# Combining expert results: early loads into resident tiles, and every third tile weighed by TensorE

## The chip, the cores and the metric

One Trainium2 chip, one of its cores. The metric is the device time of one execution in microseconds (us). The kernel before takes 4654.45 us, the median of three runs (4652.49 to 4657.18).

## The reference, cut to what matters

Two layers of a relational graph network on 6250 nodes of 256 features give `x2`. A graph-attention layer then gives each node four scores, the two best of which become gate weights `g`, and four small feed-forward experts are summed with these gates. The end of it, on which the change works, is this:

```python
topk_s, topk_i = jax.lax.top_k(scores, TOP_K)
w = jax.nn.softmax(topk_s, axis=-1)
out = jnp.zeros_like(x)
for ei in range(NUM_EXPERTS):                      # 4 experts
    g = jnp.where(topk_i == ei, w, 0.0).sum(-1)
    hh = jax.nn.gelu(x @ W1[ei] + b1[ei], approximate=False)
    out = out + g[..., None] * (hh @ W2[ei] + b2[ei])
...
x = x + ffn(layernorm(x))                          # x is x2 here
```

## The kernel before

Nodes are padded to 6272 and cut into 49 tiles (`NT`) of 128 rows, one node a partition. The program is written by hand for five engines with semaphores; a block (`nc.Block`) holds one stream for each engine, and ends when all five have finished theirs. The order within a stream is the order of the code.

Long before its end the kernel has put the experts' results, not yet weighed, in device memory as `y_d` (for each node 4 x 256 numbers, 512 KB a tile) and the node rows as `x2_d` (128 KB a tile). Both are complete when the following three stages begin, which are the last of the program:

- `gat_join` (from line 1546) joins runs of sorted edges. GpSimd issues 49 indirect gathers into `j_tot` (line 1685). Meanwhile VectorE works through seven chunks of `bounds_gat` (lines 1616 to 1618) with TensorE (line 1664); SyncE loads the chunks into two buffers `j_bounds` (line 1680). When all 49 gathers are in, VectorE goes on at line 1630.
- `gat_gates` turns the sums into gates, nearly all of it a chain of VectorE instructions. SyncE loads three small vectors for it (line 1704).
- `combine` (from line 1775) computes `acc = x2 + sum over x of gates[:, n, x] * y[:, x, :]`. It has four slots, each with one `o_y` and one `o_acc` buffer. SyncE loads both for a tile when VectorE has finished the tile four before it and the store of that tile has landed (lines 1802 to 1805). VectorE does four dependent multiply-adds for a tile (line 1816). ScalarE issues the store (line 1827). The first four tiles and the last one are written out, the others run in a hardware loop.

Of the kernel before, what the change touches and what calls it, by code (L numbers as in the profile page):

```python
# [14 lines left out]
F32 = mybir.dt.float32  # L15
BF16 = mybir.dt.bfloat16
I32 = mybir.dt.int32
ALU = mybir.AluOpType
# [54 lines left out]
def build(nc, a, out):  # L73
    ctx = ExitStack()
    with ctx:
# [1467 lines left out]
        def gat_join(srt, exs, sums20):  # L1543
# [4 lines left out]
            with phase() as sc:  # L1548
# [18 lines left out]
                with nc.Block() as block:  # L1567
# [99 lines left out]
                    @block.scalar  # L1667
                    def _(e):
                        e.wait_ge(d, mark["fades"])
                        nc.scalar.activation(fades[:, :, :], fades[:, :, :], ACT.Exp).then_inc(faded, 1)  # L1670
                        e.wait_ge(d, mark["z3"])
                        nc.scalar.activation(z3[:, :, :, :], z3[:, :, :, :], ACT.Exp).then_inc(weighed, 1)

                    @block.sync
                    def _(e):
                        for c in range(CHUNKS):
                            k = c % 2
                            if c >= 2:
                                e.wait_ge(d, mark["cross", c - 2])
                            e.dma_start(bounds[k][:, :, :], bounds_gat[:, c * C * P:(c + 1) * C * P].unsqueeze(0).to_broadcast([P, 2, C * P])).then_inc(bounds_in[k], 16)  # L1680
# [9 lines left out]
        def gat_gates(tot, exs):  # L1690
            with phase() as sc:
# [8 lines left out]
                with nc.Block() as block:  # L1700
                    @block.sync
                    def _(e):
                        for n in vec:
                            e.dma_start(vec[n][:, :], a[f"L0_ffn_{n}"].unsqueeze(0).to_broadcast([P, C16])).then_inc(vec_in, 16)
                        e.wait_ge(vec_in, 48)

# [57 lines left out]
                    @block.scalar  # L1764
                    def _(e):
                        e.wait_ge(d, mark["score"])
                        nc.scalar.activation(score[:, :, :], score[:, :, :], ACT.Exp).then_inc(e2_done, 1)
# [7 lines left out]
        def combine():  # L1775
            SLOTS = 4

            def over_slots(eng, body):

                for k in range(SLOTS):  # L1780
                    body(0, k)
                with eng.Fori(1, NT // SLOTS) as i:  # L1782
                    for k in range(SLOTS):
                        body(i, k)
                for k in range(NT % SLOTS):
                    body(NT // SLOTS, k)

            with phase() as sc:
                y = [sb(f"o_y{k}", [P, EXPERTS, D], F32, sc) for k in range(SLOTS)]
                acc = [sb(f"o_acc{k}", [P, D], F32, sc) for k in range(SLOTS)]  # L1790
                step, held = sem("o_step"), sem("o_held")
                tile_in = [sem(f"o_tile_in{k}") for k in range(SLOTS)]
                out_kept = [sem(f"o_out_kept{k}") for k in range(SLOTS)]
                with nc.Block() as block:
                    @block.sync
                    def _(e):
                        def body(i, k):
                            n = SLOTS * i + k
                            if later(i):
                                e.wait_ge(step, (n - SLOTS + 1) * EXPERTS)  # L1800
                                e.sem_inc(held, 1)  # L1801
                                e.wait_ge(out_kept[k], 16 * i)
                                e.sem_inc(held, 1)  # L1803
                            e.dma_start(y[k][:, :, :], y_d[bass.ds(n * P, P), :, :]).then_inc(tile_in[k], 16)  # L1804
                            e.dma_start(acc[k][:, :], x2_d[bass.ds(n * P, P), :]).then_inc(tile_in[k], 16)  # L1805
                        over_slots(e, body)

                    @block.vector
                    def _(e):
                        def body(i, k):  # L1810
                            n = SLOTS * i + k
                            st = Steps(e, step, n, EXPERTS)
                            e.wait_ge(tile_in[k], 32 * (i + 1))
                            for x in range(EXPERTS):
                                st.wait()
                                st(nc.vector.scalar_tensor_tensor(out=acc[k][:, :], in0=y[k][:, x, :], scalar=gates[:, bass.ds(n, 1), x],  # L1816
                                                                  in1=acc[k][:, :], op0=ALU.mult, op1=ALU.add))
                        over_slots(e, body)

                    @block.scalar  # L1820
                    def _(e):
                        def body(i, k):
                            n = SLOTS * i + k
                            rows = P if not isinstance(n, int) or n < NT - 1 else N - n * P
                            e.wait_ge(step, (n + 1) * EXPERTS)
                            e.sem_inc(held, 1)  # L1826
                            e.dma_start(out[bass.ds(n * P, rows), :], acc[k][0:rows, :]).then_inc(out_kept[k], 16)  # L1827
                        over_slots(e, body)
# [48 lines left out]
```

## Time and profile before

| what | us |
|---|---|
| median of 3 runs | 4654.45 |
| the profiled execution, its own time | 4659.72 |
| its span | 4657.8 |
| `gat_join`, first instruction to the last on VectorE | 4397.3 to 4471.2 |
| `gat_gates`, the same | 4472.1 to 4504.6 |
| `combine`, first load issued to the last multiply-add's end | 4505.5 to 4652.9 |

The span runs from the first instruction to the last; it is 1.9 us shorter than the time of the same execution. Engines are PE (TensorE, with PEld for its weight loads), DVE (VectorE), ACT (ScalarE), POOL (GpSimd) and SP (SyncE); a name with a q, such as SPq, is an engine's sequencer, which issues DMAs. The granted clock of TensorE is given as a share of 2.4 GHz. The DMA share is the mean busy share of 16 DMA engines. "Idle before" is the time for which an engine stood still ahead of a group of instructions, and behind the arrow stands what released it. The time a DMA takes "to landing" runs from its issue to the arrival of its data.

### The profile page before, as it was taken

What the parts mean: (1) busy time and instruction counts of PE and PEld (TensorE: products, weight loads), DVE (VectorE), ACT (ScalarE), POOL (GpSimd) and SP (SyncE); (2) the same over time, 40 slices, a digit from 0 to 9 for tenths busy, and PEclk for the clock granted to TensorE, in tenths of its full rate; (3) what the DMA queues carried; (4) which work ended last, traced back from release to release, by engine and by line L of the source; (5) the groups of instructions that cost most, each with busy time, mean ns of one, the idle gap of its engine ahead of it and who ended that gap; (6) DMA issues with size and microseconds to landing.
All of it is one profiled execution on the core that took longest, in us unless ns stands there. A gap on an engine that the chain in (4) does not pass through costs nothing. (4 is left out here: it accounts for less than half of the span.)

```text
span 4657.8 us, 63528 instructions
## 1 busy us (share of the span) xinstructions
PE 3688.3 (79%) x17474; PEld 3019.9 (65%) x17474; DVE 2259.8 (49%) x5524; ACT 763.8 (16%) x1361; POOL 3277.3 (70%) x3276
## 2 busy tenths in 40 slices
PE   3799999999998899999999998588899999200100
PEld 2678888888887688888888887366677677200100
DVE  6855455454553556665656555465500522212346
ACT  0122222111100222221111000122222333100000
POOL 2577777777775777777777775577777777777530
PEclk8999999999999999999999999799999999655555
DMA  6366665555543666665655554411212222111227
GB/s 205 114 202 211 211 203 195 191 182 175 183 154 122 204 207 212 206 205 188 198 188 177 168 161 130 105 31 31 42 41 45 80 60 68 40 17 23 68 94 248
DMA packets 286832, 649.99 MB, mean 140 GB/s; under 512 B 80083, under 2 KB 176116, under 8 KB 261277
## 3 DMA queue, kind: packets, MB, share of 16 engines
q0 software_dynamic: 131024, 271.43, 21.7%
q1 hardware_dynamic: 124625, 238.11, 15.6%
q10 hardware_dynamic: 30860, 136.47, 7.5%
q8 instruction: 163, 2.67, 0.2%
q14 instruction: 160, 1.31, 0.1%
HBM read 467.45 MB, written 186.31 MB: 140 GB/s over the span
## 5 line engine op out<-in xcount | busy, mean ns | idle before, releaser
L925 POOL DMA_INDIRECT e_got<-h_d,src_t x1960 | 1982.7, 1012 | 596.9 <-issue 432.2
L1016 PE MATMUL e_psA<-e_by_node,e_got 128*128 128x256 f32 x7840 | 1768.2, 382 | 67.0 <-SPq L1113 61.3
L1016 PEld LDWEIGHTS e_psA<-e_by_node,e_got 128*128 128x128 f32 x7840 | 1478.2, 191 | 272.1 <-issue 85.6
L1383 POOL DMA_INDIRECT rec<-gat_table,srt x1024 | 1053.3, 1029 | 344.6 <-issue 311.8
L875 DVE SCALAR_TENSOR_TENSOR e_by_node<-iota_row,rel_t,coef 128x256 f32<-128x256 f32 x1960 | 900.1, 482 | 346.7 <-PE e_psA L1016 333.6
L985 PE MATMUL e_psX<-basis,e_sums 128*128 128x256 f32 x3136 | 697.5, 381 | 16.2 <-DMA e_sums<-sums_d 16.2
L985 PEld LDWEIGHTS e_psX<-basis,e_sums 128*128 128x128 f32 x3136 | 600.5, 192 | 139.2 <-issue 45.8
L1052 ACT ACTIVATE e_stage<-e_psA 128x512 f32<-128x512 f32 x392 | 234.0, 597 | 2238.6 <-PE e_psA L1016 2238.6
L813 DVE TENSOR_TENSOR e_rooted_rows<-e_psX,e_bias 128x256 f32<-128x256 f32 x98 | 41.6, 425 | 797.6 <-PE e_psX L985 797.6
L1461 PE MATMUL f_psU<-f_xT,f_w 128*128 128x256 f32 (+1 forms) x1600 | 391.2, 391 | 47.1 <-ACT f_xT L1501 46.7
L1476 PE MATMUL f_psY<-f_w,f_hid 128*128 128x256 f32 x1568 | 391.0, 393 | 0.0
L1461 PEld LDWEIGHTS f_psU<-f_xT,f_w 128*128 128x128 f32 x1600 | 297.6, 196 | 89.5 <-ACT f_xT L1501 52.8
L1476 PEld LDWEIGHTS f_psY<-f_w,f_hid 128*128 128x128 f32 x1568 | 282.5, 190 | 94.7 <-issue 64.9
L1652 PE MATMUL j_psR<-ident,j_cols 128*20 128x128 f32 x4 | 1.0, 413 | 402.4 <-DVE j_chained L1590 402.4
L1652 PEld LDWEIGHTS j_psR<-ident,j_cols 128*20 128x20 f32 x4 | 0.4, 121 | 403.0 <-DVE j_chained L1590 402.8
L517 DVE TENSOR_TENSOR gat_eq_lo<-gat_lo,iota_row 128x512 bf16<-128x512 f32 x256 | 176.8, 691 | 173.8 <-PE gat_ps L531 173.8
L1055 ACT ACTIVATE e_psA<-e_zeros 128x512 f32<-128x512 f32 x392 | 235.9, 602 | 12.3
L1510 ACT ACTIVATE f_hid<-f_psU,f_b 128x256 f32<-128x256 f32 (+1 forms) x400 | 186.6, 469 | 253.0 <-PE f_psU L1461 251.8
L981 PE MATMUL e_psX<-wide,e_hT 128*128 128x512 f32 x392 | 188.2, 603 | 0.5 <-DVE e_hT L803 0.5
L1327 DVE TENSOR_TENSOR s_peak<-rec,s_fill 128x256 f32<-128x256 f32 x16 | 6.7, 421 | 319.8 <-DMA rec<-gat_table,srt 319.8
L1518 ACT ACTIVATE f_y<-f_psY 128x512 f32<-128x512 f32 (+1 forms) x100 | 58.8, 588 | 471.8 <-PE f_psY L1476 471.8
L1474 PE MATMUL f_psY<-f_b,ones 1*128 1x256 f32 x392 | 136.2, 427 | 0.0
(352 smaller groups left out, 2299.4 us busy)
## 6 DMA issues: line engine op xcount, KB each, us to landing
sums_d<-e_stage ACTq DMA_DIRECT2D x98, 1024.0 KB
e_sums<-sums_d SPq DMA_DIRECT2D x98, 1024.0 KB, 6.3
e_got<-h_d,src_t POOLq DMA_INDIRECT x1960, 2.9
o_y<-y_d SPq DMA_DIRECT2D x49, 512.0 KB, 4.0
y_d<-f_y ACTq DMA_DIRECT2D x24, 1024.0 KB
rec<-gat_table,srt POOLq DMA_INDIRECT x1024, 2.4
e_own<-h_d SPq DMA_DIRECT2D x98, 128.0 KB
run_d<-rec SPq DMA_DIRECT2D x16, 768.0 KB
```

The lines of the kernel that those rows point to most:

```text
L517: v.tensor_tensor(self.eq_lo[j][:, :, :], self.lo[:, at].unsqueeze(2).to_broadcast([P, G, P]), iota_row[:, :].unsqueeze(1).to_broadcast([P ...
L875: v.scalar_tensor_tensor(out=by_node[s % MADE][:, :, :], in0=iota_row[:, 0:WS].unsqueeze(1).to_broadcast([P, BASES, WS]), scalar=rel_t[:, ...
L925: e.indirect_dma_start(out=got[:, j, :], out_offset=None, in_=h_d[l][:, :], in_offset=bass.IndirectOffsetOnAxis(ap=src_t[:, s:s + 1], axis ...
L981: nc.tensor.matmul(psX[:, :], hT[j][:, c, :], wide[:, c, :], start=(c == 0), stop=False)
L985: m = nc.tensor.matmul(psX[:, 0:D], sums[j][:, c, b, :], basis[:, c, b, :], start=False, stop=(b == BASES - 1 and c == 1))
L1016: m = nc.tensor.matmul(psA[:, bass.ds(places[s % 4] + c * (CELL // 2), CELL // 2)], got[:, j, c * P:(c + 1) * P], by_node[s % MADE][:, :, ...
L1052: nc.scalar.activation(stage[n % 2][:, :, :, k, :].rearrange("p c b w -> p (c b) w"), psA[:, bank * CELL:(bank + 1) * CELL].rearrange("p ( ...
L1055: nc.scalar.activation(psA[:, bank * CELL:(bank + 1) * CELL].rearrange("p (h c) -> p h c", h=2), zeros[:, :].unsqueeze(1).to_broadcast([P, ...
L1383: e.indirect_dma_start(out=rec[:, n, 0:REC], out_offset=None, in_=gat_table[:, :], in_offset=bass.IndirectOffsetOnAxis(ap=srt[:, n, 0:1], ...
L1461: t = nc.tensor.matmul(psU[u % 3][:, 0:cols], w1[:, x, c, f * P:(f + 1) * P], xT[:, c, 0:cols], start=(c == 0), stop=(c == 1))
L1476: t = nc.tensor.matmul(psY[x % 2][:, j, :], hid[x % 2][:, f, j * P:(j + 1) * P], w2[:, x, f, :], start=False, stop=(f == FC - 1))
L1510: nc.scalar.activation(hid[x % 2][:, f, 0:cols], psU[u % 3][:, 0:cols], ACT.Gelu, bias=b1[:, x, f:f + 1]).then_inc(hidden, 1)
```

## The change

Three things are different.

- Buffers. `combine` has room for the node rows of all 49 tiles (`o_acc`), and 21 tiles of expert results (19 of its own and the two arrays `gat_lo` and `gat_hi`, which nothing uses any more then). A tile `n` from 21 on takes the place of tile `n - 21`. A store is never waited for but at the very end.
- Loads. SyncE issues the load of all node rows (7 sets of 7 tiles) and of the first 21 tiles of `y_d` at the start of `gat_join`. The loads that SyncE had in `gat_join` and `gat_gates` move to ScalarE's stream. In `combine` SyncE loads the other 28 tiles, each once its place is free.
- Arithmetic. Tiles are taken in threes, nothing is a loop. VectorE does the first two of a three as before, but alternates between them. The third is done by TensorE: ScalarE makes four diagonal matrices of gates (the identity matrix times the gate of each partition), TensorE multiplies `y` with them and sums in PSUM, and VectorE adds the sum to the node rows. Two sets of diagonal matrices and two PSUM banks alternate. VectorE adds the mixed tile of a three after its multiply-adds of the next three. The last tile, 48, is done by VectorE alone.

```diff
-        def gat_join(srt, exs, sums20):
+        def gat_join(srt, exs, sums20, held):
...
                     @block.scalar
                     def _(e):
-                        e.wait_ge(d, mark["fades"])
-                        nc.scalar.activation(fades[:, :, :], fades[:, :, :], ACT.Exp).then_inc(faded, 1)
-                        e.wait_ge(d, mark["z3"])
-                        nc.scalar.activation(z3[:, :, :, :], z3[:, :, :, :], ACT.Exp).then_inc(weighed, 1)
-
-                    @block.sync
-                    def _(e):
-                        for c in range(CHUNKS):
+                        def load_bounds(c):
                             k = c % 2
                             if c >= 2:
                                 e.wait_ge(d, mark["cross", c - 2])
                             e.dma_start(bounds[k][:, :, :], bounds_gat[:, c * C * P:(c + 1) * C * P].unsqueeze(0).to_broadcast([P, 2, C * P])).then_inc(bounds_in[k], 16)
+                        load_bounds(0)
+                        load_bounds(1)
+                        e.wait_ge(d, mark["fades"])
+                        nc.scalar.activation(fades[:, :, :], fades[:, :, :], ACT.Exp).then_inc(faded, 1)
+                        for c in range(2, CHUNKS):
+                            load_bounds(c)
+                        e.wait_ge(d, mark["z3"])
+                        nc.scalar.activation(z3[:, :, :, :], z3[:, :, :, :], ACT.Exp).then_inc(weighed, 1)
+
+                    @block.sync
+                    def _(e):
+                        load_early(e, held)
...
+        KEPT, SETS = 21, 7
...
+        def load_y(e, held, n):
+            y, _, y_in, _ = held
+            e.dma_start(y[n % KEPT][:, 0:EXPERTS, :], y_d[n * P:(n + 1) * P, :, :]).then_inc(y_in[n % KEPT], 16)
+
+        def load_set(e, held, g):
+            _, acc, _, acc_in = held
+            t0, t1 = g * NT // SETS, (g + 1) * NT // SETS
+            e.dma_start(acc[:, t0:t1, :], x2_d[t0 * P:t1 * P, :].rearrange("(t p) c -> p t c", p=P)).then_inc(acc_in[g], 16)
+
+        def load_early(e, held):
+
+            for g in range(SETS):
+                load_set(e, held, g)
+                for n in range(g * KEPT // SETS, (g + 1) * KEPT // SETS):
+                    load_y(e, held, n)
...
+        def combine(held):
...
+                    @block.vector
+                    def _(e):
+                        st = Steps(e, step, 0, 9999)
+
+                        def add_mixed(i):
+                            n = by_pe[i]
+                            e.wait_ge(mixed, i + 1)
+                            e.wait_ge(acc_in[n // PER_SET], 16)
+                            st(nc.vector.tensor_tensor(acc[:, n, :], acc[:, n, :], ps[i % 2][:, 0:D], ALU.add))
+                            mark["added", n, EXPERTS - 1] = st.k
+                        for i, three in enumerate(threes):
+                            for x in range(EXPERTS):
+                                for n in three[0:2]:
+                                    if x == 0:
+                                        e.wait_ge(y_in[n % KEPT], 16 * (n // KEPT + 1))
+                                        e.wait_ge(acc_in[n // PER_SET], 16)
+                                    else:
+                                        e.wait_ge(step, mark["added", n, x - 1])
+                                    st(nc.vector.scalar_tensor_tensor(out=acc[:, n, :], in0=y[n % KEPT][:, x, :], scalar=gates[:, n, x:x + 1],
+                                                                      in1=acc[:, n, :], op0=ALU.mult, op1=ALU.add))
+                                    mark["added", n, x] = st.k
+                            if i:
+                                add_mixed(i - 1)
...
+                    @block.tensor
+                    def _(e):
+                        for i, n in enumerate(by_pe):
+                            e.wait_ge(spread_gates, i + 1)
+                            e.wait_ge(y_in[n % KEPT], 16 * (n // KEPT + 1))
+                            if i >= 2:
+                                e.wait_ge(step, mark["added", by_pe[i - 2], EXPERTS - 1])
+                            for x in range(EXPERTS):
+                                m = nc.tensor.matmul(ps[i % 2][:, 0:D], diag[i % 2][:, x, :], y[n % KEPT][:, x, :], start=(x == 0), stop=(x == EXPERTS - 1))
+                            m.then_inc(mixed, 1)
+
                     @block.sync
                     def _(e):
...
+                        for n in range(KEPT, NT):
+                            e.wait_ge(step, mark["added", n - KEPT, EXPERTS - 1])
+                            load_y(e, held, n)
+
+                    @block.scalar
+                    def _(e):
+                        def spread_out(i):
+                            if i >= 2:
+                                e.wait_ge(mixed, i - 1)
                             for x in range(EXPERTS):
...
+                                m = nc.scalar.activation(diag[i % 2][:, x, :], ident[:, :], ACT.Copy, scale=gates[:, by_pe[i], x:x + 1])
+                            m.then_inc(spread_gates, 1)
+                        for n in range(NT):
+                            rows = P if n < NT - 1 else N - n * P
+                            if n % 3 == 0 and n // 3 < len(by_pe):
+                                spread_out(n // 3)
+                            e.wait_ge(step, mark["added", n, EXPERTS - 1])
+                            e.dma_start(out[n * P:n * P + rows, :], acc[0:rows, n, :]).then_inc(out_kept, 16)
+                        e.wait_ge(out_kept, 16 * NT)
```

SyncE's stream from `gat_join` to the end of `gat_gates`, before and then in the changed kernel (`o_acc` are the node rows, `x_d` is `x2_d` as the listing shortens names, `gat_lo` and `gat_hi` serve as tiles 19 and 20):

```order
L1674 UNCONDITIONAL_BRANCH
L1680 DMA j_bounds<-bounds_gat 128x2x896 x7
L1567 UNCONDITIONAL_BRANCH
L1701 UNCONDITIONAL_BRANCH
L1704 DMA q_v_b_gat<-in_L_ffn_b_gat 128x16
```

```order
L1683 UNCONDITIONAL_BRANCH
L1794 DMA o_acc<-x_d 128x7x256
L1789 DMA o_y<-y_d 128x1024 x3
...
L1794 DMA o_acc<-x_d 128x7x256
L1789 DMA o_y<-y_d 128x1024
L1789 DMA gat_lo<-y_d 128x1024
L1789 DMA gat_hi<-y_d 128x1024
L1567 UNCONDITIONAL_BRANCH
```

Seven loads of bounds have left SyncE, and 28 loads of what `combine` needs stand there now, in seven rounds of one set of node rows and three tiles of expert results.

ScalarE's stream from `gat_join` into `combine`, as the difference between the two kernels (`o_diag` are the diagonal matrices; the group of four and three rows repeats 16 times):

```order
-L1670 ACTIVATE j_fades<-j_fades 20x256
-L1672 ACTIVATE j_z<-j_z 128x588
+L1673 DMA j_bounds<-bounds_gat 128x2x896 x2
+L1677 ACTIVATE j_fades<-j_fades 20x256
+L1673 DMA j_bounds<-bounds_gat 128x2x896 x5
+L1681 ACTIVATE j_z<-j_z 128x588
...
-L1827 DMA out<-o_acc 128x256 x4
...
+L1863 ACTIVATE o_diag<-ident,gates 128x128 x4
+L1870 DMA out<-o_acc 128x256 x3
```

In `combine` ScalarE now alternates between four diagonal matrices and the stores of three tiles, and each store waits for its tile before the next diagonal matrices are begun.

VectorE's stream at the start of `combine`, before and then in the changed kernel:

```order
L1808 UNCONDITIONAL_BRANCH
L1816 SCALAR_TENSOR_TENSOR o_acc<-o_y,gates,o_acc 128x256 x16
L1782 UNCONDITIONAL_BRANCH
L1782 ISA
L1816 ISA
```

```order
L1815 UNCONDITIONAL_BRANCH
L1833 SCALAR_TENSOR_TENSOR o_acc<-o_y,gates,o_acc 128x256 x16
L1823 TENSOR_TENSOR o_acc<-o_acc,o_ps 128x256
L1833 SCALAR_TENSOR_TENSOR o_acc<-o_y,gates,o_acc 128x256 x8
L1823 TENSOR_TENSOR o_acc<-o_acc,o_ps 128x256
```

The first 16 multiply-adds are those of two threes; from then on one addition of a mixed tile (from PSUM, `o_ps`) stands behind every eight.

## Rows read from the trace of the kernel before

**Rows 1.** Page: the span, and the chain that ended last, by line.
```profile
span 4657.8 us, 63528 instructions
...
DMA o_acc<-x_d 1%; DMA out<-o_acc 1%; DVE o_acc L1816 1%; SPq L1804 0%; DVEq L1816 0%; SPq L1805 0%; ACTq L1827 0%; SPq L1803 0%; ACTq L1826 0%; DVEq L1782 0%; SPq L1782 0%; SPq L1800 0%; SPq L1801 0%; DVEq L66 0%
```

**Rows 2.** Waits from 4393 on: who waited for whom, total, times, longest.
```profile
SPq L1803 <- DMA out<-o_acc: 72.2, 31, 5.1
...
DVE o_acc L1816 <- DMA o_acc<-x_d: 35.9, 34, 4.8
DVE j_z L1630 <- DMA j_tot<-run_d,gat_last_i: 26.0, 1, 26.0
```

**Rows 3.** Timeline of gates' end and combine: start, length, what [idle before].
```profile
4504.25 0.36 DVE L1762 TENSOR_TENSOR gates<-q_score,q_best 128x196 f32<-128x196 f32 x1
4505.51 0.33 SPq L1804 DMA_DIRECT2D o_y<-y_d  x1
4509.41 2.05 DVE L1816 SCALAR_TENSOR_TENSOR o_acc<-o_y,gates,o_acc 128x256 f32<-128x256 f32 x4 [4.80 <-DMA o_acc<-x_d]
4511.58 141.95 ACTq L1827 DMA_DIRECT2D out<-o_acc  x49
4648.54 4.39 DVE L1816 SCALAR_TENSOR_TENSOR o_acc<-o_y,gates,o_acc 128x256 f32<-128x256 f32 x8 [1.68 <-DMA o_acc<-x_d]
```

**Rows 4.** Windows: length, busy time (instructions) per engine, PEclk, DMA share, GB/s.
```profile
85.00:90.00 5.00, 3.29 (x16) 3.30 (x17) 1.65 (x5) 0.00 (x0) 0.00 (x0) 0.50 1.03 356
4405.00:4437.00 32.00, 22.07 (x98) 21.37 (x98) 22.76 (x31) 0.00 (x0) 24.99 (x24) 0.50 0.50 154
4550.00:4650.00 100.00, 0.00 (x0) 0.00 (x0) 64.50 (x135) 0.00 (x0) 0.00 (x0) 0.50 0.83 266
```

**Rows 5.** DMA queues, 4508 to 4655: packets, MB, share of 16 engines.
```profile
q1 hardware_dynamic: 14013, 31.71, 67.1%
q10 hardware_dynamic: 6955, 6.34, 12.5%
```

**Rows 6.** DMA of `gat_join`, 4398 to 4430: queues, then issues with median us to landing.
```profile
q1 hardware_dynamic: 1904, 6.42, 60.4%
q0 software_dynamic: 735, 0.28, 6.1%
...
j_bounds<-bounds_gat SPq DMA_DIRECT2D x6, 896.0 KB, 5.2
j_tot<-run_d,gat_last_i POOLq DMA_INDIRECT x24, 4.1
```

**Rows 7.** The gathers of `gat_join`: durations in ns, landing, and the last of them.
```profile
L1685 POOL DMA_INDIRECT j_tot<-run_d,gat_last_i x49: 940/944/1581, 4397.9 to 4461.1; - x49
...
DMA to landing us min/median/max: 2.2/2.4/6.8
```

**Rows 8.** VectorE, back to back: page's group (mean ns), timeline near 1008, 1023.
```profile
L875 DVE SCALAR_TENSOR_TENSOR e_by_node<-iota_row,rel_t,coef 128x256 f32<-128x256 f32 x1960 | 900.1, 482 | 346.7 <-PE e_psA L1016 333.6
...
1008.14 0.42 DVE L813 TENSOR_TENSOR e_rooted_rows<-e_psX,e_bias 128x256 f32<-128x256 f32 x1 [8.14 <-PE e_psX L985]
1010.26 1.82 DVE L875 SCALAR_TENSOR_TENSOR e_by_node<-iota_row,rel_t,coef 128x256 f32<-128x256 f32 x4
1023.51 0.87 DVE L875 SCALAR_TENSOR_TENSOR e_by_node<-iota_row,rel_t,coef 128x256 f32<-128x256 f32 x2
```

**Rows 9.** ScalarE: a group by form, then timeline near 3937.
```profile
L1510 ACT ACTIVATE f_hid<-f_psU,f_b 128x128 f32<-128x128 f32 x16 | 5.9, 367 | 2.0 <-PE f_psU L1461 0.9
...
3937.60 0.42 ACT L1532 ACTIVATE rec<-rec 128x256 f32<-128x256 f32 x1
3937.93 0.40 ACT L1533 ACTIVATE s_fade<-s_fade 128x256 f32<-128x256 f32 x1
```

**Rows 10.** TensorE: timeline at the low clock, then at the full one.
```profile
86.71 3.67 PE L432 MATMUL p_ps<-ident,coef 128*128 128x128 f32 x16 [31.81 <-DVE gat_hi L326]
1034.05 6.21 PE L1016 MATMUL e_psA<-e_by_node,e_got 128*128 128x256 f32 x28
```

More of the change, by code:

```diff
@@ L1668, in _ @@
                     def _(e):
+                        def load_bounds(c):
+                            k = c % 2
+                            if c >= 2:
+                                e.wait_ge(d, mark["cross", c - 2])
+                            e.dma_start(bounds[k][:, :, :], bounds_gat[:, c * C * P:(c + 1) * C * P].unsqueeze(0).to_broadcast([P, 2, C * P])).then_inc(bounds_in[k], 16)
+                        load_bounds(0)
+                        load_bounds(1)
                         e.wait_ge(d, mark["fades"])
                         nc.scalar.activation(fades[:, :, :], fades[:, :, :], ACT.Exp).then_inc(faded, 1)
+                        for c in range(2, CHUNKS):
+                            load_bounds(c)
                         e.wait_ge(d, mark["z3"])
@@ L1675, in _ @@
                     def _(e):
-                        for c in range(CHUNKS):
[L1677 to L1680, printed above, removed]
+                        load_early(e, held)
                     @block.gpsimd
@@ L1765, in _ @@
                     def _(e):
+                        for n in vec:
+                            e.dma_start(vec[n][:, :], a[f"L0_ffn_{n}"].unsqueeze(0).to_broadcast([P, C16])).then_inc(vec_in, 16)
                         e.wait_ge(d, mark["score"])
@@ L1772, in _ @@
                         e.tensor_tensor(rs[:, :], var[:, :], minus_half[:, :].to_broadcast([P, NT]), ALU.pow).then_inc(rooted, 1)
[L1775 to L1786, printed above, removed]
-            with phase() as sc:
[L1789 to L1793, printed above, removed]
-                with nc.Block() as block:
+        KEPT, SETS = 21, 7
@@ new lines, in hold_tiles @@
+        def hold_tiles(sc):
+            y = [sb(f"o_y{k}", [P, EXPERTS, D], F32, sc) for k in range(KEPT - 2)]
+            y += [t[:, :].rearrange("p (x c) -> p x c", x=EXPERTS) for t in (gat_lo, gat_hi)]
+            acc = sb("o_acc", [P, NT, D], F32, sc)
+            y_in = [sem(f"o_y_in{k}") for k in range(KEPT)]
+            acc_in = [sem(f"o_acc_in{g}") for g in range(SETS)]
+            return y, acc, y_in, acc_in
+        def load_y(e, held, n):
+            y, _, y_in, _ = held
+            e.dma_start(y[n % KEPT][:, 0:EXPERTS, :], y_d[n * P:(n + 1) * P, :, :]).then_inc(y_in[n % KEPT], 16)
@@ new lines, in load_set @@
+        def load_set(e, held, g):
[8 more added lines that the diff above has]
+        def combine(held):
+            y, acc, y_in, acc_in = held
+            PER_SET = NT // SETS
+            threes = [[n for n in range(i, i + 3) if n < NT] for i in range(0, NT, 3)]
+            by_pe = [three[2] for three in threes if len(three) == 3]
+            with phase() as sc:
+                diag = [sb(f"o_diag{j}", [P, EXPERTS, P], F32, sc) for j in range(2)]
+                ps = [sc.enter_context(nc.psum_tensor(f"o_ps{j}", [P, 512], F32)) for j in range(2)]
+                step, out_kept, spread_gates, mixed = sem("o_step"), sem("o_out_kept"), sem("o_spread_gates"), sem("o_mixed")
+                mark = {}
+                with nc.Block() as block:
+                    @block.vector
[20 more added lines that the diff above has]
+                                add_mixed(i - 1)
+                        assert len(by_pe) == len(threes) - 1
+                    @block.tensor
[8 more added lines that the diff above has]
+                            m.then_inc(mixed, 1)
@@ L1795, in _ @@
                     @block.sync
                     def _(e):
[L1797 to L1818, printed above, removed]
+                        for n in range(KEPT, NT):
+                            e.wait_ge(step, mark["added", n - KEPT, EXPERTS - 1])
+                            load_y(e, held, n)
@@ L1820, in _ @@
                     @block.scalar
                     def _(e):
[L1822 to L1828, printed above, removed]
@@ L1854, in build @@
                 exs, sums20 = sb("exs", [P, NT, HEADS], F32, gs), sb("sums20", [P, NT, REC], F32, gs)
-                gat_join(srt, exs, sums20)
+                held = hold_tiles(gs)
+                gat_join(srt, exs, sums20, held)
                 gat_gates(sums20, exs)
-            combine()
+                combine(held)
 def kernel(**inputs):
```

6 lines of the change are left out of this document (1 added, 5 removed).

## The prediction

> **What bounds the kernel now.** I read the chain of waits on the page first: the work that ended last is a cycle of a load of node rows, VectorE's multiply-adds and a store [rows 1]. The list of waits tells why it is a cycle: SyncE stood 72.2 us waiting for stores before it could load again, and VectorE 35.9 us for node rows [rows 2]. The timeline gives the length: the gates end at 4504.25 + 0.36 = 4504.6, the first load is issued at 4505.5, the first multiply-add starts at 4509.4 after 4.8 us of waiting, and the last ends at 4648.54 + 4.39 = 4652.9, 4.9 us before the end of the span [rows 3]. So `combine` takes 147.4 us to that point and a tail of 4.9. No resource is full there: in 4550 to 4650 VectorE is busy 64.5 of 100 us and the DMA engines 0.83 [rows 4]. What bounds it is a round trip over four slots, with a DMA share near its end.
>
> In `gat_join`, ahead of it, POOL issues 49 gathers from 4397.9 to 4461.1 [rows 7], and VectorE had nothing else to do for the last 26.0 us of that [rows 2]. The DMA engines are hardly used, 6.42 MB of bounds and gathers of 0.28 MB in 32 us [rows 6] and nearly nothing after. That is the room into which the change puts 17.4 MB.
>
> **The change part by part.**
>
> *The early loads.* 21 tiles of 0.524 MB and 49 of 0.131 make 11.0 + 6.4 = 17.4 MB. The SP queue moved 31.71 MB in 67.1% of 147 us, so 321 GB/s with the engines full, and the ACT queue 6.34 MB in 12.5%, so 345 [rows 5]. The early loads are 54 us of all engines, the seven bounds (6.4 MB in 60.4% of 32 us [rows 6]) 19, the gathers 2 for each 24 [rows 6], so 4: 77 us, from 4397 to about 4475. The gates end at 4504.6, so all is there when `combine` starts. What it can cost is in `gat_join`. VectorE's chunks need bounds that now share with SyncE's loads; a load took 5.2 us to land [rows 6], twice that would add 5 us to each of three pairs of chunks and some 5 at the start, 20 us in all, and the 26.0 us of waiting covers it. The gathers are not covered. While bounds were moving they landed in 4.1 us, else in 2.4 (at most 6.8), and POOL's issue kept its pace of (4461.1 - 4397.9) / 48 = 1.32 us [rows 6, 7]. So only the last one's landing counts: 1.7 us later by the medians, 4.4 by the largest, nothing if the loads are through. I take +2, bounds 0 and +10 (a queue of gathers that builds up). The vectors of `gat_gates` are three small loads, needed 7 us after their issue: nothing.
>
> *The start.* VectorE need not wait for its first loads: it starts about 1 us behind the gates, at 4505.6, instead of 4509.4.
>
> *VectorE's work.* A dependent multiply-add had a pitch of 2.05 / 4 = 0.51 us [rows 3]. Alternating between two tiles makes neighbours independent. Four such instructions without a wait between took 1.82 us and two took 0.87 [rows 8]; with 0.48 for one (the mean of the group [rows 8]) that is a pitch of 0.45 or 0.39. I take 0.43; the bounds are 0.39 and 0.51. The addition from PSUM is the 0.42 of L813 [rows 8]. A three costs VectorE 8 x 0.43 + 0.45 = 3.9 us (3.5 to 4.6), where the loop took 147.4 x 3 / 49 = 9.0.
>
> *The round over three engines.* This is the new wait. ScalarE issues the store of tile 3i+2 before it makes the diagonal matrices for the next three, and that store waits until VectorE has added the mixed tile, which stands behind the following eight multiply-adds. So from one addition to the next: to ScalarE 0.12 (VectorE ends at 4509.41 + 2.05, the store is issued at 4511.58 [rows 3]); one DMA issue, about 0.35 + 0.04; four ACTIVATEs of 128 x 128. One such with an operand for each partition took 0.367, and two in a row started 0.33 apart where one lasted 0.42 [rows 9], so a pitch of 0.27 and 3 x 0.27 + 0.37 = 1.18. Then 0.1 to TensorE. Its price depends on the clock: 16 products of 128 columns, 2048 in all, took 3.67 us at a granted clock of 0.50, which is 1.2 GHz [rows 4, 10]. Four of 256 are half of that, 1.9, with a first weight load 2.1. At 2.4 GHz 28 such took 6.21 us, 0.22 apiece [rows 10], so four with load and drain are 1.05. In `gat_join` TensorE was busy 22 us of 32 and the clock stayed at 0.50 [rows 4]; in `combine` it would work 2 us in each 4.4. I take 2.1. To VectorE 0.03, the addition 0.42. Sum: 0.12 + 0.39 + 1.18 + 0.1 + 2.1 + 0.03 + 0.42 = 4.35 us. That is more than VectorE's 3.9, so this round sets the pace and VectorE waits some 0.45 us in each.
>
> The Trainium skill prices the same ACTIVATEs ("ScalarE: Activation LUTs", "What ACT_TABLE_LOAD costs"): 186 ns and 0.833 ns an element, 93 more for an operand of a value per partition, with neighbours overlapping by 93. An estimate from that page is 0.386 for one and 1.27 for four, a round of 4.44 and 1.4 us more in all; the trace's 0.367 for the same shape decides.
>
> *The DMAs in `combine`.* 28 tiles and 49 stores are left: 14.7 MB at 321 GB/s is 46 us, 6.4 MB at 345 is 19, together 65 us with the engines full, 77 at the 0.83 seen. Early on demand outruns this (3 x 0.655 = 1.97 MB for each 4.35 us), but a load has 21 tiles, seven rounds or 30 us, until it is used. The last tile's load would land at 4507 + 63 = 4570, or 4507 + 75 = 4582; it is wanted at 4576. I count nothing for it, and keep the second for a rival.
>
> *The sum.* VectorE starts at 4505.6, does 16 multiply-adds (6.9) and the first addition (0.45): 4512.9. Then 15 rounds of 4.35, 65.3: 4578.2. The tail was 4.9 and now has a second store issued behind the first, 0.4: 4583.5. With +2 from `gat_join` 4585.5, against 4657.8: a span 72.3 us shorter. The profiled execution took 4659.72 and would take 4587.4; the median of the runs is 5.3 us below it, so 4654.45 - 72.3 = 4582.
>
> **The rivals.**
>
> *TensorE's clock rises, VectorE paces.* For it: the work is dense enough to be near the cases where the clock rose. Against: 22 us of 32 at 0.50. The round would be 3.3, below VectorE's 3.9: 15 x 0.45 = 6.8 less, 4575.
>
> *DMA paces the end.* If the share does not pass 0.83, the last load lands at 4582; four dependent multiply-adds and the tail of 5.3 end at 4590, and the join's +2 gives 4592, 6.5 us later than my sum: 4589. For it: writes and reads mixed never gave more there. Against: 356 GB/s at a share of 1.03 [rows 4], and 21 open slots instead of four.
>
> *The early loads hold up `gat_join`.* A backlog of gathers, or bounds so late that the 26 us are used up, costs some 10 us instead of 2: 4590. For it: 77 us of DMA work begin at once where the gathers need 65.
>
> *Slower.* If each gather takes its turn behind what SyncE has queued and POOL is held back by it, the pitch rises above 1.32 us for all 49. The gain of 74 us without the join's term is gone at 74 / 49 = 1.5 us more each, a pitch of 2.8. At the landing time of 4.1 us as a pitch it would be 136 us, so 4654 - 74 + 136 = 4716. [...] 
>
> *The change doesn't do what it says.* Should the early loads be held back until `combine`, 38.5 MB would be moved there, 117 us with the engines full: about 29 us less than before, 4625.
>
> **How the numbers follow.** The forecast has 0.49, the clock's rise 0.15, DMA pacing 0.14, the held-up join 0.17, slower 0.03, no early loads 0.02. The predicted time is 4582. The low end is the clock's rise with a VectorE pitch of 0.39 and no cost in the join: 3.6 for a three, 4571, and I go to 4570. The high end is the held-up join and DMA pacing together, 8 + 7 us, and VectorE at 0.51, whose 4.6 would pace the round, 3.8 more: 4601, so 4602. Beyond lie the last two cases and a remainder. A measurement tells 0.2%, 9 us, from no change. All cases but one lie far beyond that: faster 0.96, same 0.01, slower 0.03.
>
> **What would show it.** In the profile of the changed kernel: the first multiply-add within 2 us of the gates, without a DMA wait; the additions from PSUM 4.3 to 4.4 us apart, VectorE idle 0.4 to 0.5 us ahead of each and released by TensorE; four products in about 2 us at a clock of 0.50; the last gather's issue at 4461 as before and VectorE's next step within 5 us of it; a DMA share above 0.9 in the first 50 us of `combine`. The prediction is wrong if VectorE waits for `o_y`, if the additions are further apart than 5 us, or if POOL's pitch in `gat_join` moves.

## The result and the profile after

The changed kernel took 4611.39 us (median of 4, 4600.53 to 4616.89), the kernel before 4653.47 on the same chip: a ratio of 0.9907, 95% interval 0.9887 to 0.9927. A second measurement of the same two kernels on another chip, told below, gave 0.9882 (0.9867 to 0.9898). It is faster, as forecast, but by 42 to 54 us and not by 72. The predicted 4582 and its range, 4570 to 4602, both lie below it.

The page of the changed kernel: its first line, and the chain of work that ended last, by line:

```profile
span 4609.3 us, 62941 instructions
...
PE o_ps L1848 1%; DVE o_acc L1833 1%; ACT o_diag L1863 0%; ACTq L1870 0%; DVE o_acc L1823 0%; DVEq L1830 0%
```

The DMAs that stood first in the chain of before [rows 1] are gone. What is left is the cycle that the prediction drew: a store's issue on ScalarE, the diagonals, TensorE, VectorE. The waits from the join on (engine and line, whom it waited for, total, times, longest):

```profile
PE o_ps L1848 <- ACT o_diag L1863: 97.9, 16, 62.6
ACT o_diag L1863 <- DVE o_acc L1833: 68.2, 15, 6.0
...
DVE o_acc L1823 <- PE o_ps L1848: 32.7, 15, 2.8
```

SyncE's 72.2 us for stores and VectorE's 35.9 for node rows [rows 2] have given way to 32.7 us in which VectorE waits for the mixed tile, 2.2 us in each of 15 rounds. 0.45 was forecast. One whole round, in the changed kernel's timeline (start, length, engine, line, [idle before <- what ended it]):

```profile
4558.25 0.42 DVE L1823 TENSOR_TENSOR o_acc<-o_acc,o_ps 128x256 f32<-128x256 f32 x1 [2.42 <-PE o_ps L1848]
4558.59 3.25 DVE L1833 SCALAR_TENSOR_TENSOR o_acc<-o_y,gates,o_acc 128x256 f32<-128x256 f32 x8
...
4558.71 0.36 ACTq L1870 DMA_DIRECT2D out<-o_acc  x1
4559.11 0.40 ACT L1863 ACTIVATE o_diag<-ident,gates 128x128 f32<-128x128 f32 x1 [4.73 <-DVE o_acc L1833]
...
4559.72 0.68 ACT L1863 ACTIVATE o_diag<-ident,gates 128x128 f32<-128x128 f32 x2
...
4560.45 3.46 PE L1848 MATMUL o_ps<-o_y,o_diag 128*128 128x256 f32 x8 [2.23 <-ACT o_diag L1863]
4563.94 0.42 DVE L1823 TENSOR_TENSOR o_acc<-o_acc,o_ps 128x256 f32<-128x256 f32 x1 [2.10 <-PE o_ps L1848]
```

Read it down. The addition ends at 4558.67, and the store is issued at 4558.71 for 0.36. The four ACTIVATEs run from 4559.11 to 4560.40, 1.29. TensorE starts at 4560.45 and takes 3.46, and the next addition starts at 4563.94. From addition to addition that is 5.69 us, where 4.35 was forecast, and one row makes the difference: TensorE was given 2.1. Its row says **x8**, and the program has four products for each tile. The row of the PSUM tile `o_ps`, over the whole combine (count, shortest/median/longest in ns):

```profile
L1848 PE MATMUL o_ps<-o_y,o_diag x112: 379/634/796, 4512.8 to 4602.5; 128*128 128x256 f32 x112
```

With 16 more that read `gat_hi` there are 128 records for 16 tiles of four products, so 64 products: each float32 product leaves two records.

The start of the combine in the timeline: the gates, the first two threes, the first addition.

```profile
4510.18 0.36 DVE L1761 TENSOR_TENSOR gates<-q_score,q_best 128x196 f32<-128x196 f32 x1
4511.57 6.42 DVE L1833 SCALAR_TENSOR_TENSOR o_acc<-o_y,gates,o_acc 128x256 f32<-128x256 f32 x16 [1.03 <-PEq L97]
4517.91 0.42 DVE L1823 TENSOR_TENSOR o_acc<-o_acc,o_ps 128x256 f32<-128x256 f32 x1
```

VectorE starts 1.03 us behind the gates, against 4.8 in before [rows 3], and waits for no load. The windows of the changed kernel (length, busy time and instructions of PE, PEld, DVE, ACT, POOL, granted clock, DMA share, GB/s): the join with the early loads, the rest up to the gates, and the combine:

```profile
4403.00:4466.00 63.00, 23.45 (x104) 22.04 (x104) 28.52 (x54) 0.41 (x1) 47.96 (x48) 0.50 1.02 382
4466.00:4510.00 44.00, 0.00 (x0) 0.00 (x0) 28.11 (x61) 1.06 (x2) 9.72 (x3) 0.50 0.03 10
4511.00:4604.00 93.00, 55.08 (x128) 37.50 (x128) 59.26 (x148) 20.44 (x64) 0.00 (x0) 0.61 0.64 225
```

The early loads fill the DMA engines, share 1.02, until the last gather is issued at 4466.9, and are through by about 4467. In the combine VectorE is busy 59 of 93 us.

### The profile page after: what moved, and what is told of

Same layout as the page of the kernel before. It is cut to its first block and busy times, and to the rows that moved or that the text cites. A ratio compares the mean times of both kernels' runs of the same rounds, so it can differ in the third digit from the quotient of the medians.

```text
span 4609.3 us, 62941 instructions
## 1 busy us (share of the span) xinstructions
PE 3757.3 (82%) x17602; PEld 3060.0 (66%) x17602; DVE 2225.0 (48%) x5476; ACT 784.9 (17%) x1425; POOL 3275.5 (71%) x3276
## 3 DMA queue, kind: packets, MB, share of 16 engines
q1 hardware_dynamic: 121617, 231.66, 15.1%
q14 instruction: 162, 1.33, 0.1%
```

## Where the error lies

The span came out 23.8 us longer than my sum (4609.3 against 4585.5), in four parts.

| part | forecast | measured | difference |
|---|---|---|---|
| start of the join (same code ahead of it) | 4397.3 | 4403.1 | +5.8 |
| start of the join to end of the gates | 109.4 (107.35 and 2) | 107.5 | -1.9 |
| end of the gates to the last addition's end | 73.6 | 93.05 | +19.5 |
| to the end of the span | 5.3 | 5.7 | +0.4 |

The first part is no effect of the change: over the eleven profiles of this study, all with the same code ahead of the join, its start lay between 4390.0 and 4406.0. Comparisons below therefore go from the start of the join on, where before took 260.5 us and the changed kernel 206.2. The third part is the rounds: 15 took 4603.17 - 4517.91 = 85.3 us, 5.68 each, where 65.3 were forecast; the first two threes gave 0.6 back. The median is off by 29.4 us, 5.6 more than the span, because before's profiled execution lay 5.3 above its median and that of the changed kernel 0.3 below.

## The experiments

The theory after the result: the round is the right mechanism and TensorE's term in it is mis-sized by a factor of two, since I read records as products. The rivals: the clock, or the DMA engines, or ScalarE's place in the round. Each run gives its whole time, its ratio to before, and its own profile from the start of the join on.

### Half the products

PE multiplies two of the four experts of its tiles; the others are left out of those tiles' output.

```diff
-                            for x in range(EXPERTS):
-                                m = nc.tensor.matmul(..., start=(x == 0), stop=(x == EXPERTS - 1))
+                            for x in range(2):
+                                m = nc.tensor.matmul(..., start=(x == 0), stop=(x == 1))
```

> TensorE multiplies only two of the four experts of each third tile (the output of these tiles lacks the other two); ScalarE still makes four matrices. Theory (each product of float32 goes through TensorE as two passes of 0.43 us at the low clock, eight for a tile, and they stand on the round): four passes less, 1.5 to 1.8 us less a round at either mix of clocks, the additions about 4.1 us apart instead of 5.72, 24 us less, near 4587. Rival (the time on the round is ScalarE's or the semaphores'): under 5 us less.

4585.03 us, ratio 0.9844 (0.9828 to 0.9861), 186.9 us from the join on. Its timeline:

```profile
4541.71 2.08 PE L1848 MATMUL o_ps<-o_y,o_diag 128*128 128x256 f32 x4 [2.23 <-ACT o_diag L1863]
4543.83 0.42 DVE L1823 TENSOR_TENSOR o_acc<-o_acc,o_ps 128x256 f32<-128x256 f32 x1 [0.72 <-PE o_ps L1848]
```

Two products, four records, 2.08 us, at a granted clock of 0.50 from 4510 to 4570. The additions are 4.28 to 4.31 us apart, once 4.59, 4.31 in the mean. This is the round of the prediction (4.35, with 2.1 for TensorE). The price of a record and the way the terms add up were right, and the other terms were off by 0.1 at most and cancel. The number of records was half of the real one. The expectation was missed a little: 1.37 us less a round and not 1.5 to 1.8, because the changed kernel's clock was in part above 0.50 and this one's was not. In the changed kernel, a tile whose four products fell wholly into the low clock, and the window around it:

```profile
4537.13 3.78 PE L1848 MATMUL o_ps<-o_y,o_diag 128*128 128x256 f32 x8 [2.23 <-ACT o_diag L1863]
```

```profile
4535.00:4541.00 6.00, 3.78 (x8) 2.52 (x8) 3.58 (x10) 1.28 (x4) 0.00 (x0) 0.50 1.03 371
```

Four products take 3.78 us and two take 2.08, so 0.85 for each more, and the rounds with 3.78 are 6.0 us long.

### The diagonals one round earlier

The ACTIVATEs are made ahead of the store that they stood behind.

```diff
+                        spread_out(0)
                         for n in range(NT):
...
-                            if n % 3 == 0 and n // 3 < len(by_pe):
-                                spread_out(n // 3)
+                            if n % 3 == 2 and n // 3 + 1 < len(by_pe):
+                                spread_out(n // 3 + 1)
```

> ScalarE makes the diagonal matrices of the next three before it waits for the store of the tile that TensorE mixes; nothing else differs. Theory (the round over ScalarE, TensorE and VectorE sets the pace, 5.72 us a three): the round is gone, VectorE's own 8 x 0.397 + 0.43 = 3.6 us a three sets the pace or TensorE's 3.8, VectorE no longer waits ahead of the additions, 15 x 2 = about 30 us less than the changed kernel, near 4580. Rival 1 (DMA sets the pace once the round is gone, 21.1 MB at 350 GB/s are 60 us): 4585 to 4590, with VectorE waiting for expert results. Rival 2 (VectorE waits for something else than this round): no difference, 4611.

4574.63 us, ratio 0.9814 (0.9797 to 0.983), 177.1 us from the join on. Timeline, where it runs evenly:

```profile
4539.27 0.40 DVE L1823 TENSOR_TENSOR o_acc<-o_acc,o_ps 128x256 f32<-128x256 f32 x1
4539.60 3.24 DVE L1833 SCALAR_TENSOR_TENSOR o_acc<-o_y,gates,o_acc 128x256 f32<-128x256 f32 x8
...
4539.70 1.33 ACTq L1871 DMA_DIRECT2D out<-o_acc  x3
...
4542.41 1.99 PE L1848 MATMUL o_ps<-o_y,o_diag 128*128 128x256 f32 x8 [1.49 <-ACT o_diag L1863]
4542.76 0.40 DVE L1823 TENSOR_TENSOR o_acc<-o_acc,o_ps 128x256 f32<-128x256 f32 x1
...
4558.30 4.41 ACTq L1871 DMA_DIRECT2D out<-o_acc  x3
...
4567.60 0.42 DVE L1823 TENSOR_TENSOR o_acc<-o_acc,o_ps 128x256 f32<-128x256 f32 x1 [2.67 <-PE o_ps L1848]
```

and its window over eight such rounds:

```profile
4522.00:4550.00 28.00, 15.10 (x62) 10.74 (x61) 28.00 (x73) 10.25 (x32) 0.00 (x0) 1.00 1.02 397
```

The round through ScalarE and TensorE is off the path: 3.50 from addition to addition, VectorE busy 28.00 of 28. Twice near the end VectorE still waits, 3.7 us in all. Ahead of the second wait ScalarE's queue took 4.41 us over three store issues, where three took 1.33 earlier in the same run, and the diagonals stood behind them. No load was waited for, so the rival (DMA sets the pace) is out.

### No TensorE at all

Pairs of tiles instead of threes; VectorE does all of it.

```diff
-            by_pe = [three[2] for three in threes if len(three) == 3]
+            threes = [[n for n in range(i, i + 2) if n < NT] for i in range(0, NT, 2)]
+            by_pe = []
...
-                            if i:
-                                add_mixed(i - 1)
-                        assert len(by_pe) == len(threes) - 1
```

> Buffers and early loads as in the changed kernel, but VectorE does all 49 tiles, two at a time in alternation; TensorE and the diagonal matrices are gone. Theory: 196 multiply-adds at 0.397 are 78 us from 4511.6 to 4590, where the changed kernel's three-way round ends at 4604: 14 us less than the changed kernel, near 4597, so TensorE's part costs more than it gives. Rival (TensorE's third relieves VectorE, as meant): slower than the changed kernel, and DMA is no limit in either.

4589.92 us, ratio 0.9848 (0.9832 to 0.9864), 192.4 us from the join on. Its window:

```profile
4505.00:4584.00 79.00, 0.00 (x0) 0.00 (x0) 77.87 (x197) 0.00 (x0) 0.00 (x0) 0.50 0.69 264
```

196 multiply-adds in 78.05 us, a pitch of 0.40: VectorE never waits. So as it is written, giving a third of the tiles to TensorE costs 206.2 - 192.4 = 14 us. What makes the changed kernel faster than before is the loads, the alternation of tiles and the freedom from the four slots together, and not TensorE; of these three only the loads were tried alone (below). With the diagonals made early TensorE's third does gain: 192.4 - 177.1 = 15 us.

### The clock kept up

Eight products of the identity with itself behind each of PE's tiles, into a bank of their own that nobody reads.

```diff
                             m.then_inc(mixed, 1)
+                            for _ in range(8):
+                                nc.tensor.matmul(fill[:, 0:P], ident[:, :], ident[:, :], start=True, stop=True)
```

> The changed kernel, with eight products of the identity matrix with itself (128 columns each, into a bank of their own) behind each of TensorE's tiles, in the time in which it waits. The round over three engines stays. Theory (the granted clock falls in these waits, and the eight passes take 3.0 to 3.8 us because of it): the clock is 1.0 in combining, the eight passes take 2.0 as in the kernel with early diagonal matrices, the round 4.2 instead of 5.72, about 22 us less than the changed kernel. Rival (the fillers do not keep the clock up, or stand in the way of the next tile): within 5 us of the changed kernel or slower.

4580.38 us, ratio 0.9825 (0.9809 to 0.9841), 184.7 us from the join on. Timeline and, under it, the window:

```profile
4540.73 1.99 PE L1849 MATMUL o_ps<-o_y,o_diag 128*128 128x256 f32 x8 [0.45 <-ACT o_diag L1866]
...
4542.56 1.95 PE L1852 MATMUL o_fill<-ident 128*128 128x128 f32 x16
4542.76 0.42 DVE L1824 TENSOR_TENSOR o_acc<-o_acc,o_ps 128x256 f32<-128x256 f32 x1 [0.64 <-PE o_ps L1849]
```

```profile
4515.00:4576.00 61.00, 54.52 (x344) 48.78 (x345) 50.38 (x126) 17.93 (x57) 0.00 (x0) 1.00 0.83 320
```

Again eight fillers leave sixteen records. The granted clock is 1.00 (2.4 GHz) and the eight records of the real products take 1.99 us instead of 3.0 to 3.8. VectorE's wait for them falls from 32.7 us to 10.9, and the path from the join on from 206.2 to 184.7. Work that nobody needs made the kernel 21.5 us shorter, and 7.7 shorter than the one without TensorE. In the changed kernel TensorE stands at 0.61 on average: the clock rose, but only in parts of the combine. That the round, 4.23, comes near the forecast 4.35 is chance: the forecast had half of the records at the low clock, this run has all of them at twice that clock.

### The loads not early

`load_early` moved from the join to the start of SyncE's part of the combine, once in the changed kernel, once together with the early diagonals.

```diff
-                    @block.sync
-                    def _(e):
-                        load_early(e, held)
...
                     def _(e):
+                        load_early(e, held)
                         for n in range(KEPT, NT):
```

> The changed kernel, but the loads of node rows and of the first 21 tiles are issued at the start of the combining stage and not of the join. Theory (the early loads moved 17.4 MB out of the way at no cost in the join): 38.5 MB at 350 GB/s are 110 us from 4505, the end near 4625 to 4630, 15 to 20 us slower than the changed kernel. Rival (the round of 5.72 us hides the loads even then): under 5 us slower, since 92 us of rounds are not far from 110.

> The kernel with early diagonal matrices, but node rows and the first 21 tiles are loaded at the start of the combining stage. Theory (early loads were worth only 11 us in the changed kernel because its round hid the loads; without the round the DMAs set the pace): 38.5 MB at 400 GB/s are 96 us, the stage ends about 105 us behind the gates as with late loads and the round (111), so 30 to 40 us slower than the kernel with early diagonal matrices. Rival (early loads have a worth of their own, such as in the order of transfers): the same 11 us.

With the changed kernel's round: 4621.51 us, 0.9919 (0.9902 to 0.9935), 224.0 us from the join on. With early diagonals: 4608.38, 0.989 (0.9874 to 0.9907), 211.6 us. VectorE's waits from the end of the gates on, of the first:

```profile
DVE o_acc L1830 <- DMA o_y<-y_d: 28.3, 14, 7.3
DVE o_acc L1820 <- PE o_ps L1845: 21.0, 10, 3.6
```

and of the second:

```profile
DVE o_acc L1830 <- DMA o_y<-y_d: 36.4, 22, 7.3
```

Early loading is worth 224.0 - 206.2 = 17.8 us in the changed kernel (the second expectation had 11) and 211.6 - 177.1 = 34.5 once the round is gone. The prediction's case of no early loads was 4625, 43 us above its forecast: near the 4621.51 measured, though made up otherwise, of DMA time alone and with no slow round in it. With late loads the DMA engines are full (share 1.01 to 1.05, 383 to 404 GB/s, over the first 54 to 60 us of the combine) and take part of the time that the round would take anyway.

### Two rounds ahead

```diff
+                        spread_out(0)
+                        spread_out(1)
                         for n in range(NT):
...
+                            if n % 3 == 2 and n // 3 + 2 < len(by_pe):
+                                spread_out(n // 3 + 2)
```

> Diagonal matrices made two threes ahead instead of one. In the kernel with one ahead VectorE ran at 3.5 us a three until ScalarE was held up in issuing stores (4.4 us for three) while the DMA engines were full, and two additions then waited 3.7 us for TensorE. Theory (that hold-up made the matrices late): the two waits go, 4 to 6 us less than with one ahead. Rival (the last tiles' loads are late anyway): no difference, VectorE waits for expert results instead.

4569.99 us, ratio 0.9802 (0.9786 to 0.9819), 173.4 us from the join on. Its window, then its timeline near the end:

```profile
4515.00:4570.00 55.00, 34.56 (x125) 25.77 (x123) 54.37 (x140) 17.90 (x56) 0.00 (x0) 0.88 1.00 377
```

```profile
4555.11 4.02 ACTq L1872 DMA_DIRECT2D out<-o_acc  x1
...
4560.23 0.40 DVE L1823 TENSOR_TENSOR o_acc<-o_acc,o_ps 128x256 f32<-128x256 f32 x1
...
4564.32 0.42 DVE L1823 TENSOR_TENSOR o_acc<-o_acc,o_ps 128x256 f32<-128x256 f32 x1 [0.53 <-PE o_ps L1848]
```

A single store issue stands 4.02 us in ScalarE's queue, and the additions behind it still come on time: the second set of diagonals was made already. VectorE waits 0.5 us for TensorE in the whole combine, and is busy 54.37 of 55. From the join on it is 3.7 us less than with one ahead, just under the 4 to 6 expected.

### Both again, on one chip

> The changed kernel itself, once more. From the start of the join to the end its profile was 54.3 us shorter than before's, while the medians differed by 42 and the ratio's interval ended at 52. Theory (the stages ahead of the join, which are the same code, start the join anywhere between 4390 and 4406 us in the eight profiles so far, and the first timing drew late ones): the ratio is near 0.9883, which is 54 us, and the profile from the join on is again 206 us long. Rival (something in the changed kernel makes the stages ahead of it 6 to 11 us slower): the ratio is again 0.9907 and the join starts late again.

> The kernel with diagonal matrices two threes ahead, once more, beside the changed kernel on the same chip. From the join on it was 173.4 us long against 206.2: it should take 33 us less than the changed kernel, a ratio to before near 0.9813 by the stage times (0.9802 measured).

The changed kernel again: 4609.64 us beside 4663.52 of before, ratio 0.9882 (0.9867 to 0.9898), 206.9 us from the join on. Two rounds ahead again: 4579.19, 0.9819 (0.9806 to 0.9833), 172.8. From the join on both repeat to within 0.7 us; the ratios of one kernel differ between chips by up to 0.0025, some 12 us, which fits the changing start of the join. On this chip the best version is 30 us ahead of the changed kernel (34 from the join on, 33 expected) and 84 ahead of before.

All from the start of the join on, in us:

| kernel | to the end | addition to addition, mean of 15 | VectorE waits for TensorE |
|---|---|---|---|
| before | 260.5 | | |
| changed | 206.2, 206.9 | 5.68, 5.73 | 32.7, 33.4 |
| loads not early | 224.0 | | 21.0 |
| no TensorE | 192.4 | | |
| half the products | 186.9 | 4.31 | 12.1 |
| clock kept up | 184.7 | 4.23 | 10.9 |
| diagonals early, loads not | 211.6 | | 0 |
| diagonals early | 177.1 | 3.50 where it does not wait | 3.7 |
| diagonals two ahead | 173.4, 172.8 | 3.50 where it does not wait | 0.5 |

## Why the prediction was wrong, step by step

*TensorE's term of the round: the step that failed.* I wrote that "16 products of 128 columns, 2048 in all, took 3.67 us" and that "four of 256 are half of that". The 16 are records, and eight products: the row [rows 10] counts records. Four products of 256 columns are eight records, as many columns as in that row, so 3.67 and not 1.9. The round by that row is 0.12 + 0.39 + 1.18 + 0.1 + 3.67 + 0.03 + 0.42 = 5.91, against a measured 5.68 with a clock that was partly above 0.50, and against 6.0 in the rounds at 0.50. The prediction's own sign of being wrong, additions more than 5 us apart, is what the trace shows. The evidence was in my own rows. The join makes one `j_ps` product for each of 49 tiles, and its window has 98 TensorE instructions [rows 4]. The Trainium skill ("FP8 and Floating Point Precision", "TensorE Precision Notes") has the reason: true float32 goes through the array in four passes. As an estimate from that page of the Trainium skill, with one column a cycle in each pass, a product of 256 columns is 4 x 256 cycles, 0.85 us at 1.2 GHz, and four are 3.4. The trace agrees: at 0.50 each product more took 0.85 us (2.08 for two, 3.78 for four), and the other 0.4 comes once for each group. By that estimate the round would have been 5.65 and the span near 4605.

*The mechanism of the round: right.* VectorE is released by TensorE 15 times, ScalarE's store stands between the addition and the diagonals, and half the products give the forecast round to within 0.04 us in the mean.

*The other terms of the round: right to 0.1 each.* Measured, with the forecast in brackets: start of ScalarE 0.04 (0.12), store issue with its gap 0.40 (0.39), ScalarE to TensorE 0.05 (0.1), TensorE to VectorE 0.03 (0.03), addition 0.42 (0.42). The 0.1 and the 0.03 stood on no row of the prediction. The four ACTIVATEs took 1.28 to 1.29, not 1.18. Here the Trainium skill's estimate (1.27 for four, "ScalarE: Activation LUTs", "What ACT_TABLE_LOAD costs") was nearer than my row: the median of the 64 is 0.387 us, the 0.367 of [rows 9] was of another operation. It is 0.1 us a round, 1.6 in all.

*VectorE's pitch: right, a little high.* 16 multiply-adds in 6.42 us is 0.396, near the bound of 0.39 (0.43 taken), and 3.5 for a three, not 3.9. It only shows where the round is gone.

*The start: right.* 1.03 us behind the gates, forecast about 1.

*The early loads: right in direction, dearer in the forecast than here.* Loads, bounds and gathers took about 64 us instead of 77, from 4403 to 4467, since the engines moved 382 GB/s where I used 321. VectorE waited 14.0 us for bounds (5.3 before), which came off its wait for the last gather, 17.4 instead of the 26.0 of [rows 2]: 8.6 us of that slack used, not 20. The wait for bounds in before, then in the changed kernel:

```profile
DVE j_below L1616 <- DMA j_bounds<-bounds_gat: 5.3, 3, 2.2
```

```profile
DVE j_below L1616 <- DMA j_bounds<-bounds_gat: 14.0, 6, 3.8
```

The end of the join in the changed kernel's timeline:

```profile
4466.87 0.94 POOL L1690 DMA_INDIRECT j_tot<-run_d,gat_last_i  x1 [0.30 <-issue]
4469.31 0.36 DVE L1630 TENSOR_TENSOR j_z<-j_tot,j_pen_n 128x196 f32<-128x196 f32 x1 [17.38 <-DMA j_tot<-run_d,gat_last_i]
```

The last gather came back 2.44 us after its issue (2.3 before), and POOL's pitch stayed at (4466.87 - 4403.70) / 48 = 1.32. But the gathers ahead of it were slowed, as the prediction feared. The times from issue to landing of all 49 are in the trace of the changed kernel run again, and of the kernel with early diagonals and late loads, which has no early loads in its join:

```profile
DMA to landing us min/median/max: 3.4/5.3/7.0
```

```profile
DMA to landing us min/median/max: 2.3/2.5/6.9
```

A gather lands 2.8 us later in the median, more than the 1.7 that I took from the bounds, and in the run again VectorE's next step comes 3.45 us after the last issue. It costs nothing noticeable, 107.5 us to the end of the gates against 107.35, because only the last gather is waited for and the loads ended as it was issued. With slower loads, as forecast, the +2 could have come true.

*The rivals.* Slower: no, POOL's pitch did not move with the engines full, though the landing more than doubled. The prediction's step from 1904 packets to "a turn is a tenth of it" does not hold: 1904 is 7 x 256 rows of the bounds, 3.5 KB each, and 16 more for each load, so the count goes by rows and does not show how many of them make a turn. A held-up join: no, 107.5 us against 107.35 of before. DMA paces the end: no, VectorE waits for no load. No early loads: no, and that kernel took 224.0 from the join on. The clock's rise: in part, 0.61; it holds the loss at 20 us where rounds of 6.0, all at the low clock, would have cost 15 x (6.0 - 4.35) = 25. None of the rivals is what happened.

*The range.* It took the TensorE term as known, since a row "showed" it, and spread only over clock, DMA and VectorE. A term that is multiplied by 15 and rests on a reading of one row needed a bound of its own. The low end also left out the 2 us of the join that its sentence takes off: by its own terms it is 4569, not 4571. The time missed the upper end by 9 us, 5.8 of which are the late start of the join; the second measurement's ratio, times 4654.45, gives 4600, inside the range. That is luck and no merit of the sum: the round was 5.73 us there, not 4.35. The chance of 0.96 for faster was well placed: no misreading of this size could have eaten a gain of 72 us.

## What to carry to other kernels

Before a group's row is used as a price, divide its count by the number of instructions that the program issues: a float32 product is two records. In a cycle over several engines, look at what stands in front of the preparing work in its queue. Here four ACTIVATEs moved ahead of a store were worth 29 us, and two rounds of lead 4 more, because they also cover a store issue that takes 4 us. Early loads are worth only what the path behind them lets through: 18 us behind a slow round, 34.5 without it.

## What the runs showed of the hardware

- The kernel with the less busy TensorE had the higher clock. With diagonals early it was busy 15.1 of 28 us (54%), idle 1.5 us between tiles, and granted 1.00. In the changed kernel it was busy 55 of 93 (59%), idle 2.2 us and more between tiles, and granted 0.50 to 0.67 over stretches of 10 us, 0.61 in the mean. A record cost 3.46 / 8 = 0.43 us in the changed kernel and 1.99 / 8 = 0.25 with diagonals early. With the waits filled, busy 55 of 61 us, the granted clock was 1.00 and a record again 0.25. Why one holds and the other swings was not tried beyond the fillers, and stays open.
- The DMA engines moved 397 to 413 GB/s at a share of 1.02 to 1.05 with loads and stores mixed, above the 356 at 1.03 of [rows 4] and the 321 worked out from [rows 5].
- With the engines full, one store's issue on ScalarE took 4.02 us and three together 4.41, where one took 0.36 and three 1.33. The 1.33 fell at a share of 1.04 too, so full engines alone do not explain it. What holds it was not tried.
- Under full engines GpSimd's gathers landed 5.3 us after their issue in the median instead of 2.5, and GpSimd went on issuing one each 1.3 us.
